# Masked attention with biases added by TensorE and a fused row-minimum pass, and the latent heads' weight products moved into the quantizing stage

## Chip, cores and metric

The kernel runs on one core of a Trainium2 chip. The metric is the device time of one execution in microseconds (us); three executions of the kernel before gave a median of 1398.41 us.

## The reference, cut to what matters

Two layers act on x of 4 x 512 tokens with 512 channels. Layer 0 adds a masked softmax, whose scores are multiplied by the normalised tokens themselves, and then a gated feed-forward network whose operands are scaled to fp8. Layer 1 adds a latent attention with 16 heads and a routed network. The lines that the change touches:

```python
x = x + _L0_xattn_ref(ctx_512, ctx_512, mask_SxS2_bk1, mask_BxS2_bf0, _layernorm(x, axis=-1), ...)
    scores = jnp.einsum('bsh,bth->bst', qp, kp) * scaling
    scores = scores * qc_score
    mask = attn_mask[None, :, :] | key_padding_mask[:, None, :]
    scores = jnp.where(mask, -jnp.inf, scores)
    return jax.nn.softmax(scores, axis=-1)
x = x + _L0_ffn_ref(_layernorm(x, axis=-1), ...)
    w_scale = jnp.max(jnp.abs(Wr), axis=1, keepdims=True) / FP8_MAX
    qw = _fp8(Wr / w_scale)
x = x + _L1_xattn_ref(_layernorm(x, axis=-1), ctx_512, ...)
    q_hk = (hidden_q @ Wq.T).reshape(b, s, H, K)
    q_big = jnp.einsum('bshk,hkq->bshq', q_hk, w_kc_q)
    q_r = jnp.einsum('bshq,hqr->bhsr', q_big, W_qr)
    ctx_lat = jnp.einsum('bhsd,hkd->bshk', ctx_c, w_kc_kv)
    out = ctx_lat.reshape(b, s, H * K) @ Wo.T
x = x + _L1_ffn_ref(_layernorm(x, axis=-1), ...)
```

Of layer 1 the kernel never makes q_hk, q_big or ctx_lat. For every head it multiplies weights first: mid = w_kc_q^T W_qr (128 x 64), a = Wq mid (512 x 64), b = w_kc_kv Wo (128 x 512). These 16 "head products" depend on weights alone.

## The kernel before, in words

The 2048 tokens are 16 tiles of 128 (four to a batch), and the residual stream x_res stays in SBUF through layer 0. `program` runs six stages one behind the other through `stage` (L1802). Each stage is a block in which every engine has its own stream, written out by hand in the order in which it is to run; engines meet through counting semaphores alone. Between two blocks SP clears the semaphores and all engines meet.

1. `stage_masked_attention`, L76 to L299. The masks are turned into f32 biases by ACT. Per tile of 128 tokens: PE multiplies queries by keys (L204); DVE normalises the tile of x (L278), multiplies it with the scaled scores (L284), adds the bias (L287), takes the negated row maximum (L289); ACT takes exp with the row sum (L229); DVE inverts the sum (L270) and adds the softmax to x (L272). `update` of tile n-1 comes behind the maximum of tile n on DVE. POOL adds the two masks of a tile into `both_bias` (L181, 16 times) and gathers the reordered rows of the gate and up weights (L185).
2. `stage_quantize`, L306 to L553. DVE takes the row maxima of the down weights (L497) and of all 22 chunks of the gate and up weights (L499) and makes scales of them. Then three kinds of chunk pass through one pipeline: 22 weight chunks, 16 token tiles, 4 down chunks (each 128 rows). ACT scales a chunk twice (L442, L443), DVE rounds it in two steps (L515, L521), PE transposes it (L490), ACT and DVE in turn copy the result out of PSUM (L473, L400). POOL centres a token tile behind each of the first chunks. ACT makes the tokens' sums (L455) ahead of the weights and their squares (L449) among the down chunks; the token maxima come behind the weights (L528).
3. `stage_quantized_gated`, L556 to L739: the network itself. SP loads here the first two pairs of head weights for the next stage (L793).
4. `stage_prepare_heads`, L805 to L1049. Eight steps, each for a pair of heads and two tiles of tokens: products by PE (mid L956, b L960, a L965), each split into a high part, copied by ACT (L990, L993), and a rest, subtracted by DVE (L1025, L1028). The b parts stay in SBUF as `out_w`; the a parts go to DRAM (`s_a`, L897). In the same steps the tiles of x are normalised (L1035), transposed (L971), split (L998, L1039) and stored (`s_xT`, L901). The statistics of all 16 tiles come first (L1014). POOL's queue stores the rotated keys and values.
5. `stage_latent_attention`, L1052 to L1446, reads `s_a`, `s_xT` and the keys back, and takes `out_w` from SBUF.
6. `stage_routed_experts`, L1453 to the end, is not touched.

The order of the work around the change is the written order of each engine's stream and, for DMAs, the order of issue on a queue. The stages are strict borders: nothing of a later stage starts before every engine has left the one before it, apart from loads that an earlier stage issues.

## Time and profile before

| | |
|---|---|
| runs, median (lowest to highest) | 1398.41 us (1397.34 to 1400.18) |
| profiled execution, its own time | 1393.09 us |
| span of the profiled execution | 1391.3 us |
| PE, DVE, ACT, POOL busy | 80%, 72%, 50%, 32% of the span |
| mean granted TensorE clock | 0.884 of full speed |
| DMA | 141.79 MB, mean 102 GB/s |
| tile loop of the masked attention | 27.9 to 90.4 us |
| quantizing | 92.5 to 215.5 us |
| gated network | 217.5 to 384.5 us |
| preparing the heads | 386.6 to 493.3 us |
| latent attention, routed experts | 493.3 us to the end |

A share of busy time is a mean over stages with different limits, so the table is read with its lower half: the stages follow each other without overlap, and a stage's length is set by whatever ends last inside it. The borders are those at which the engines' work of one stage ends and that of the next begins in the timeline.

### The profile page before, as it was taken

Reading aid. Unit: us, or ns where it says so; the run is one execution under the profiler, and the core shown is the slowest. Engines: PE = TensorE matmul, PEld = TensorE weight load, DVE = VectorE, ACT = ScalarE, POOL = GpSimd, SP = SyncE. Lnnn points to the kernel's source line nnn. Section 1 sums busy time; section 2 is a strip of 40 time slices with the busy share of each in tenths; the row PEclk is TensorE's granted clock in tenths of the full one; section 3 lists DMA queues with packets and bytes.
Section 4 is the critical chain, followed back from the end, with each engine's and each line's share of the span. In section 5 each row is a group of like instructions: output and inputs, shape, how many; then the busy total and the mean of one; then the engine's idle time right before and its main releaser. Section 6 shows DMA issues by size and latency. Waiting matters only on the chain. (4 is left out here: it accounts for less than half of the span.)

```text
span 1391.3 us, 18962 instructions
## 1 busy us (share of the span) xinstructions
PE 1119.1 (80%) x5573; PEld 838.3 (60%) x5573; DVE 996.7 (72%) x1899; ACT 692.5 (50%) x1374; POOL 450.0 (32%) x403
## 2 busy tenths in 40 slices
PE   3422227988667648999999999999999999949998
PEld 1101113444255536788888888888888888737886
DVE  5999965999764427777777777777777777628885
ACT  2247694666423326655565655656555565402221
POOL 3817003454360004333333333334333333300000
PEclk8555557999867759999999999999999999978999
DMA  7401003000069882334334343342433422042101
GB/s 261 131 27 50 0 1 148 0 31 31 31 208 358 268 268 72 96 80 144 92 103 126 77 144 81 106 136 64 141 96 99 137 60 57 1 163 75 38 30 46
DMA packets 70907, 141.79 MB, mean 102 GB/s; under 512 B 8237, under 2 KB 36679, under 8 KB 69575
## 3 DMA queue, kind: packets, MB, share of 16 engines
q1 hardware_dynamic: 67943, 131.20, 30.9%
q0 software_dynamic: 2912, 9.96, 2.2%
q8 instruction: 25, 0.41, 0.1%
q14 instruction: 27, 0.22, 0.1%
HBM read 77.16 MB, written 30.42 MB: 77 GB/s over the span
## 5 line engine op out<-in xcount | busy, mean ns | idle before, releaser
L1251 POOL TENSOR_TENSOR l_prob<-l_prob,l_rinv 128x512 f32<-128x512 f32 x256 | 266.3, 1040 | 497.7 <-DVE l_rinv L1414 497.7
L1373 ACT ACTIVATE l_pT<-l_psp 128x512 fp32r<-128x512 f32 x256 | 153.0, 597 | 239.7 <-PE l_psp L1293 239.6
L1306 PE MATMUL l_psc<-l_pT,l_kv 128*128 128x512 f32 x768 | 240.9, 422 | 0.0
L1422 DVE TENSOR_REDUCE l_nmax<-l_pss 128x1 f32<-128x512 f32 x256 | 174.9, 683 | 63.1 <-PE l_pss L1286 60.4
L1426 DVE TENSOR_TENSOR l_pT<-l_psp,l_pT 128x512 fp32r<-128x512 f32 x256 | 176.7, 690 | 57.5 <-ACT l_pT L1373 56.7
L1321 PE MATMUL l_pso<-out_w,l_cT 128*128 (+1 forms) x768 | 208.9, 396 | 3.1 <-DVE l_acc L1439 3.1
L1378 ACT ACTIVATE l_prob<-l_pss,l_nmax 128x512 f32<-128x512 f32 x256 | 175.4, 685 | 46.1 <-DVE l_nmax L1422 41.0
L1321 PEld LDWEIGHTS l_pso<-out_w,l_cT 128*128 128x128 f32 x768 | 144.0, 188 | 38.7 <-DVE l_acc L1439 4.9
L1293 PE MATMUL l_psp<-ident,l_prob 128*128 128x128 f32 x1024 | 156.2, 275 | 10.4 <-POOL l_prob L1251 10.2
L1286 PE MATMUL l_pss<-l_kst,l_qst 128*128 128x512 f32 x512 | 161.4, 397 | 2.3 <-ACT l_prob L1378 1.2
L1293 PEld LDWEIGHTS l_psp<-ident,l_prob 128*128 128x128 f32 x1024 | 124.3, 140 | 55.8 <-POOL l_prob L1251 27.7
L1306 PEld LDWEIGHTS l_psc<-l_pT,l_kv 128*128 128x128 f32 x768 | 125.7, 190 | 11.2 <-DVE l_pT L1426 0.2
L1286 PEld LDWEIGHTS l_pss<-l_kst,l_qst 128*128 128x128 f32 x512 | 96.8, 190 | 26.5 <-ACT l_prob L1378 2.2
L1270 PE MATMUL l_psqk<-l_xT,l_aw 128*128 128x512 f32 x384 | 101.0, 400 | 1.4 <-DVE l_kpair L1403 1.4
L490 PE MATMUL w_pst<-ident_b,w_q 128*128 128x128 bf16 x196 | 28.3, 308 | 71.8 <-DVE w_q L521 71.8
L1270 PEld LDWEIGHTS l_psqk<-l_xT,l_aw 128*128 128x128 f32 x384 | 73.6, 193 | 18.6 <-DVE l_kpair L1403 2.1
L625 POOL TENSOR_TENSOR g_gate<-g_gate,g_up 128x1408 f32<-128x1408 f32 x16 | 50.9, 3179 | 74.2 <-DVE g_hq L712 61.2
L490 PEld LDWEIGHTS w_pst<-ident_b,w_q 128*128 128x128 bf16 x196 | 17.5, 134 | 82.6 <-DVE w_q L521 82.6
L1432 DVE TENSOR_TENSOR l_cT<-l_psc,l_cT 128x512 fp32r<-128x512 f32 x64 | 44.3, 691 | 31.8 <-ACT l_cT L1385 31.8
L667 PE MATMUL g_psg<-w_guT,tokens_qT 128*128 128x512 bf16 (+1 forms) x192 | 44.5, 385 | 19.3 <-DVE g_gate L717 12.9
L1399 DVE TENSOR_TENSOR l_qst<-l_psqk,l_qst 64x512 fp32r<-64x512 f32 x64 | 44.0, 688 | 20.4 <-ACT l_qst L1351 19.4
L204 PE MATMUL a_pss<-a_kT,a_qT 128*128 128x512 f32 (+1 forms) x32 | 26.5, 947 | 38.0 <-DVE a_z L284 21.9
(197 smaller groups left out, 1827.9 us busy)
## 6 DMA issues: line engine op xcount, KB each, us to landing
l_kst<-l_kpair SPq DMA_DIRECT2D x128, 256.0 KB, 4.4
l_aw<-s_a SPq DMA_DIRECT2D x32, 512.0 KB, 3.2
p_w<-in_head_weights SPq DMA_DIRECT2D x8, 1728.0 KB, 11.2
s_xT<-p_xT SPq DMA_DIRECT2D x16, 512.0 KB, 9.6
l_xT<-s_xT SPq DMA_DIRECT2D x16, 512.0 KB, 7.4
x_res<-in_x SPq DMA_DIRECT2D x4, 1024.0 KB, 12.3
s_x<-x_res SPq DMA_DIRECT2D x4, 1024.0 KB, 4.3
s_a<-p_a SPq DMA_DIRECT2D x8, 512.0 KB, 9.5
```

Of the source, the lines that this page charges most:

```text
L490: ins = pe.transpose(ps_t[:, bank, (k % 8) * P:(k % 8 + 1) * P], q[:, start + k * P:start + (k + 1) * P], ident_b[:])
L625: pool.tensor_tensor(gate[:, m % 3, :], gate[:, m % 3, :], up[:, m % 2, :], ALU.mult).then_inc(prod_done, 1)
L1251: pool.tensor_tensor(prob[:, j % 4, :], prob[:, j % 4, :], rinv[:, j % 4:j % 4 + 1].broadcast_to([P, S]), ALU.mult).then_inc(normed, 1)
L1270: ins = pe.matmul(ps_qk[:], a_w[:, slot, x, c, :], xT[:, c, y, :], start=(c == 0 and m == 0), stop=(c == KC - 1 and m == 2))
L1286: ins = pe.matmul(ps_s[:, j % 2, :], q_st[:, pair % 2, h, t * P:(t + 1) * P], k_st[:, pair % 2, h, x, :], start=(x == 0), stop=(x == 1))
L1293: ins = pe.transpose(ps_p[:, at % 2, c * P:(c + 1) * P], prob[:, at % 4, c * P:(c + 1) * P], ident[:])
L1306: ins = pe.matmul(ps_c[:, slot, :], kv[:, x, c, :], pT[:, slot, y, c, :], start=(c == 0 and m == 0), stop=(c == TPB - 1 and m == 2))
L1321: ins = pe.matmul(ps_o[:], cT[:, slot, x, t * P:(t + 1) * P], w, start=((k, x, y) == products[0]), stop=((k, x, y) == products[-1]))
L1373: act.activation(pT[:, (at // 4) % 2, 0, :, (at % 4) * P:(at % 4 + 1) * P], ps_p[:, at % 2, :].rearrange("p (c n) -> p c n", n=P), ACT.Cop ...
L1378: act.activation(prob[:, j % 4, :], ps_s[:, j % 2, :], ACT.Exp, bias=nmax[:, j % 4:j % 4 + 1], accum_out=rsum[:, j % 4:j % 4 + 1]).then_in ...
L1422: dve.tensor_reduce(nmax[:, j % 4:j % 4 + 1], ps_s[:, j % 2, :], AX_X, ALU.max, negate=True).then_inc(max_done, 1)
L1426: dve.tensor_tensor(pT[:, slot, 1, :, cols], ps_p[:, at % 2, :].rearrange("p (c n) -> p c n", n=P), pT[:, slot, 0, :, cols].bitcast(F32), ...
```

## The change

- **Masked attention.** The two masks become bf16 biases of +1e30, and PE adds them for each tile by two matmuls with a bf16 identity into PSUM (`bias`); POOL's `both_bias` is gone. ACT normalises the tile of x (`normalize`) with a shift that POOL makes. The scaled scores change sign, and one DVE pass (`tensor_tensor_reduce`) adds the bias and takes the row minimum. DVE's update also accumulates the row sum of the new x. ACT takes the squares of 11 tiles here (`square`). The loops are unrolled.
- **Quantizing.** The weight maxima come in groups of 6, 8 and 8 chunks, of which the first stands ahead of the chunks and the others among them; token sums are gone, five squares stand at the start. The down chunks are halved (768 and 640 columns, eight of them, two slots). Among the chunks, at 16 of the 46 places that `head_at` picks, stand the products of one head each: PE at that place and two places later, ACT two and four places later, DVE three and five places later. Weights of a head come in two loads (557 KB for mid and a, 327 KB for b), each with two buffers; the b parts of a head and the a parts of a pair each have one buffer, and go to DRAM (`s_b`, `s_a`, 512 KB a store), all on SP's queue.
- **Preparing.** `stage_prepare` keeps only statistics (per batch), the tiles of x, one after the other, and the keys and values, whose stores move from POOL's queue to SP's.
- **Latent attention.** `out_w` is loaded from `s_b`, by 16 loads of 512 KB, four with each of the first four pairs.

```diff
+            def bias(n):
+                after(pe, max_done, n - 1)
+                pe.matmul(ps_bias[:, n % 2, :], ident_h[:], mask_bias[:, n % TPB, :], start=True, stop=False)
+                pe.matmul(ps_bias[:, n % 2, :], ident_h[:], pad_bias[:, n // TPB, :], start=False, stop=True).then_inc(bias_mm, 1)
...
-                act.activation(prob[:, t % 2, :], z[:, t % 2, :], ACT.Exp, bias=nmax[:, t % 2:t % 2 + 1],
+                act.activation(prob[:, t % 2, :], z[:, t % 2, :], ACT.Exp, scale=-1.0, bias=nmax[:, t % 2:t % 2 + 1],
...
+            def normalize(n):
+                act.wait_ge(shifts, n // TPB + 1)
+                after(act, z_scaled, n - 1)
+                act.activation(xn[:, n % 2, :], x_res[:, n, :], ACT.Identity, bias=shift[:, n:n + 1], scale=rstd[:, n:n + 1]).then_inc(xn_done, 1)
+            def square(n):
+                act.wait_ge(tok_means, n // TPB + 1)
+                after(act, tok_squares, n)
+                act.activation(unread[:], x_res[:, n, :], ACT.Square, bias=tok["neg_mean"][:, n:n + 1], accum_out=tok["sq"][:, n:n + 1]).then_inc(tok_squares, 1)
...
-                dve.scalar_tensor_tensor(tile_or(x_res, n), prob[:, s, :], rinv[:, s:s + 1], tile_or(x_res, n),
-                                         ALU.mult, ALU.add).then_inc(x_done, 1)
+                dve.scalar_tensor_tensor(x_res[:, n, :], prob[:, s, :], rinv[:, s:s + 1], x_res[:, n, :],
+                                         ALU.mult, ALU.add, accum_out=tok["sum"][:, n:n + 1]).then_inc(x_done, 1)
...
-                after(dve, z_scaled, n - 1)
-                dve.tensor_scalar(xn[:, s, :], tile_or(x_res, n), column(mean, n), column(rstd, n),
-                                  ALU.subtract, ALU.mult).then_inc(xn_done, 1)
...
-                dve.scalar_tensor_tensor(z[:, s, :], ps_s[:, s, :], SCALE, xn[:, s, :], ALU.mult, ALU.mult).then_inc(z_scaled, 1)
+                dve.scalar_tensor_tensor(z[:, s, :], ps_s[:, s, :], -SCALE, xn[:, s, :], ALU.mult, ALU.mult).then_inc(z_scaled, 1)
                 dve.wait_ge(z_scaled, n + 1)
-                dve.wait_ge(both_made, n + 1)
-                dve.tensor_tensor(z[:, s, :], z[:, s, :], both_bias[:, t, :], ALU.add).then_inc(z_done, 1)
-                dve.wait_ge(z_done, n + 1)
-                dve.tensor_reduce(nmax[:, s:s + 1], z[:, s, :], AX_X, ALU.max, negate=True).then_inc(max_done, 1)
-                if not isinstance(n, int) or n:
+                dve.tensor_tensor_reduce(z[:, s, :], z[:, s, :], ps_bias[:, s, :], 1.0, 3.0e38, ALU.add, ALU.min, nmax[:, s:s + 1]).then_inc(max_done, 1)
...
-        DOWN = dict(chunks=KC, width=FF, slots=2, seen=N + NT)
+        DOWN = dict(chunks=2 * KC, width=6 * P, slots=2, seen=N + NT)
         KINDS = (WEIGHTS, TOKENS, DOWN)
-        ALL = N + NT + KC
+        ALL = N + NT + 2 * KC
...
+        TOPS = ((0, 6), (6, 14), (14, N))
+        TOPS_AT = {4: 1, 11: 2}
...
+            k = (o - 1) * H // (ALL - 7)
+            return k if 0 <= k < H and (o < 2 or (o - 2) * H // (ALL - 7) < k) else None
...
+            for k in range(H):
+                if k + 2 < H:
+                    sp.wait_ge(b_mm, k + 1)
+                    load_out(k + 2)
+                    sp.wait_ge(a_mm, k + 1)
+                    load_mid(k + 2)
+                sp.wait_ge(b_lo, k + 1)
+                sp.dma_start(scr["b"][k], b_parts[:].rearrange("p a n -> p (a n)").bitcast(F32)).then_inc(b_stored, 16)
+                if k % 2:
+                    sp.wait_ge(a_lo, k // 2 + 1)
+                    sp.dma_start(scr["a"][k // 2], a_parts[:].rearrange("p a c h r -> p (a c h r)").bitcast(F32)).then_inc(a_stored, 16)
...
+            def keep_mid(k):
+                act.wait_ge(mid_mm, k + 1)
+                after(act, a_mm, k - 1)
+                act.activation(mid[:, k % 2, :], ps_m, ACT.Copy).then_inc(mid_done, 1)
+            def keep_out(k):
+                act.wait_ge(b_mm, k + 1)
+                after(act, b_stored, 16 * k)
+                act.activation(b_parts[:, 0, :], ps_b[:, k % 2, :], ACT.Copy).then_inc(b_hi, 1)
+            def keep_queries(i):
+                act.wait_ge(a_mm, 2 * i + 2)
+                after(act, a_stored, 16 * i)
+                act.activation(a_parts[:, 0], ps_a[:], ACT.Copy).then_inc(a_hi, 1)
+            def heads(o):
+                if (k := head_at(o - 2)) is not None:
+                    keep_mid(k)
+                    keep_out(k)
+                if (k := head_at(o - 4)) is not None and k % 2:
+                    keep_queries(k // 2)
...
+            def head_mid(k):
+                pe.wait_ge(mid_loaded[k % 2], 16 * (k // 2 + 1))
+                after(pe, mid_done, k)
+                w = mid_weights[:, k % 2, :]
+                for c in range(QC):
+                    ins = pe.matmul(ps_m, w[:, c * P:(c + 1) * P], w[:, QC * P + c * R:QC * P + (c + 1) * R], start=(c == 0), stop=(c == QC - 1))
+                ins.then_inc(mid_mm, 1)
+            def head_out(k):
+                pe.wait_ge(out_loaded[k % 2], 16 * (k // 2 + 1))
+                after(pe, b_lo, k - 1)
+                pe.matmul(ps_b[:, k % 2, :], out_weights[:, k % 2, :DC], out_weights[:, k % 2, DC:], start=True, stop=True).then_inc(b_mm, 1)
+            def head_queries(k):
+                pe.wait_ge(mid_done, k + 1)
+                if k % 2 == 0:
+                    after(pe, a_lo, k // 2)
+                for c in range(KC):
+                    ins = pe.matmul(ps_a[:, c, k % 2, :], mid_weights[:, k % 2, QC * (P + R) + c * P:QC * (P + R) + (c + 1) * P], mid[:, k % 2, :], start=True, stop=True)
+                ins.then_inc(a_mm, 1)
+            def heads(o):
+                if (k := head_at(o)) is not None:
+                    head_mid(k)
+                    head_out(k)
+                if (k := head_at(o - 2)) is not None:
+                    head_queries(k)
...
+            def keep_out_rest(k):
+                dve.wait_ge(b_hi, k + 1)
+                dve.tensor_tensor(b_parts[:, 1, :], ps_b[:, k % 2, :], b_parts[:, 0, :].bitcast(F32), ALU.subtract).then_inc(b_lo, 1)
...
+                    if kind is WEIGHTS and c in TOPS_AT:
+                        weight_tops(TOPS_AT[c])
+                    if kind is WEIGHTS and c == NT:
+                        token_tops(0)
+                    if kind is WEIGHTS and c == N - 3:
+                        down_tops()
...
+            def load_out(q):
+                for h in range(QUAD * q, QUAD * (q + 1)):
+                    sp.dma_start(out_w[:, h].rearrange("p a n -> p (a n)").bitcast(F32), scr["b"][h]).then_inc(out_loaded[q], 16)
...
+                    if first and p < H // QUAD:
+                        load_out(p)
```

How the streams stand, at three places. In each row the names are the operation's result, then its operands, then the counters that it waits for.

DVE in the masked attention, one tile in its steady order; `a_z` is the product of scores and tile, `a_nmax` the row extreme. Before:

```order
L278 TENSOR_SCALAR a_xn<-x_res,mean,rstd 128x512 [waits a_z_scaled]
L284 SCALAR_TENSOR_TENSOR a_z<-a_pss,a_xn 128x512 [waits a_exp_done,a_score_mm,a_xn_done]
L287 TENSOR_TENSOR a_z<-a_z,a_bothb 128x512 [waits a_both_made,a_z_scaled]
L289 TENSOR_REDUCE a_nmax<-a_z 128x1 [waits a_z_done]
L270 RECIPROCAL a_rinv<-a_rsum 128x1 [waits a_exp_done]
L272 SCALAR_TENSOR_TENSOR x_res<-a_prob,a_rinv,x_res 128x512 [waits a_rinv_done]
```

Now:

```order
L318 SCALAR_TENSOR_TENSOR a_z<-a_pss,a_xn 128x512 [waits a_exp_done,a_score_mm,a_xn_done]
L321 ISA a_z,a_nmax<-a_z,a_psbias 128x512 [waits a_bias_mm,a_z_scaled]
L321 ISA a_nmax 128x1
L307 RECIPROCAL a_rinv<-a_rsum 128x1 [waits a_exp_done]
L309 SCALAR_TENSOR_TENSOR x_res,tok_sum<-a_prob,a_rinv,x_res 128x512 [waits a_rinv_done]
```

Four passes over 128x512 became three: the normalising left the engine, the addition and the maximum are one pass and its small second row, and the update names a second result.

ACT in the quantizing stage, among the weight chunks; `w_bparts` holds a head's b parts, `w_aparts` a pair's a parts. Before:

```order
L442 ACTIVATE w_big<-w_raw,w_inv 128x512 [waits w_rounded]
L443 ACTIVATE w_v<-w_raw,w_inv 128x512
L442 ACTIVATE w_big<-w_raw,w_inv 128x512 [waits w_rounded]
L443 ACTIVATE w_v<-w_raw,w_inv 128x512
L473 ACTIVATE w_guT<-w_pst 128x4x128 [waits w_turned]
```

Now:

```order
L526 ACTIVATE w_big<-w_raw,w_inv 128x512 [waits w_rounded,w_scales]
L527 ACTIVATE w_v<-w_raw,w_inv 128x512
L542 ACTIVATE w_mid<-w_pssmall 128x64 [waits w_a_mm,w_mid_mm]
L547 ACTIVATE w_bparts<-w_psb 128x512 [waits w_b_stored,w_b_mm]
L552 ACTIVATE w_aparts<-w_psa 128x512 [waits w_a_stored,w_a_mm]
L526 ACTIVATE w_big<-w_raw,w_inv 128x512 [waits w_rounded,w_scales]
L527 ACTIVATE w_v<-w_raw,w_inv 128x512
L580 ACTIVATE w_guT<-w_pst 128x4x128 [waits w_turned]
```

Between two chunks now stand copies that wait for PE's product and for the landing of the store before (`w_b_stored`, `w_a_stored`); the next chunk's scaling is behind them.

SP in the quantizing stage; before, its queue had only the scales:

```order
L409 DMA w_scale_rows<-w_scaleT 26x128 [waits w_scaleT_done]
L411 DMA scale_rows<-w_scale_rows 128x3328 [waits w_scale_stored]
L316 UNCONDITIONAL_BRANCH [waits w_rows_loaded]
L1813 UNCONDITIONAL_BRANCH [waits barrier_Pool_Activation_PE_DVE_SP_release]
L1816 ISA x22
```

Now, two heads of it:

```order
L472 DMA w_outweights<-in_head_weights 128x640 [waits w_b_mm]
L469 DMA w_midweights<-in_head_weights 128x1088 [waits w_a_mm]
L484 DMA s_b<-w_bparts 128x1024 [waits w_b_lo]
L472 DMA w_outweights<-in_head_weights 128x640 [waits w_b_mm]
L469 DMA w_midweights<-in_head_weights 128x1088 [waits w_a_mm]
L484 DMA s_b<-w_bparts 128x1024 [waits w_b_lo]
L487 DMA s_a<-w_aparts 128x1024 [waits w_a_lo]
```

A head's store stands behind two loads for the head after next, the second of which waits for this head's last product.

## Rows read from the trace of the kernel before

**Rows 1.** Windows by stretch: span, busy (xcount) of PE, PEld, DVE, ACT, POOL; PEclk, DMA share, GB/s

```profile
27.90:90.40 62.50, 27.35 (x32) 8.43 (x32) 59.81 (x96) 14.75 (x35) 39.34 (x35) 0.58 0.33 94
92.50:215.50 123.00, 28.67 (x197) 17.57 (x197) 99.97 (x121) 94.86 (x172) 29.26 (x22) 0.50 0.04 15
386.60:493.30 106.70, 70.56 (x336) 56.32 (x336) 52.29 (x99) 31.89 (x65) 23.74 (x26) 0.69 0.83 278
493.30:512.00 18.70, 8.48 (x20) 5.56 (x21) 2.07 (x3) 3.06 (x4) 0.00 (x0) 0.59 0.98 298
512.00:600.00 88.00, 77.12 (x382) 59.96 (x381) 61.77 (x122) 53.29 (x120) 35.36 (x34) 0.96 0.37 102
```

**Rows 2.** Timeline of DVE, masked attention, one tile: start, duration, engine, line, operation

```profile
82.32 0.54 DVE L278 TENSOR_SCALAR a_xn<-x_res,mean,rstd 128x512 f32 x1
82.90 0.69 DVE L284 SCALAR_TENSOR_TENSOR a_z<-a_pss,a_xn 128x512 f32<-128x512 f32 x1
83.62 0.69 DVE L287 TENSOR_TENSOR a_z<-a_z,a_bothb 128x512 f32<-128x512 f32 x1
84.35 0.69 DVE L289 TENSOR_REDUCE a_nmax<-a_z 128x1 f32<-128x512 f32 x1
84.95 0.15 DVE L270 RECIPROCAL a_rinv<-a_rsum 128x1 f32<-128x1 f32 x1
85.14 0.75 DVE L272 SCALAR_TENSOR_TENSOR x_res<-a_prob,a_rinv,x_res 128x512 f32 x1
85.81 0.54 DVE L278 TENSOR_SCALAR a_xn<-x_res,mean,rstd 128x512 f32 x1
```

**Rows 3.** Timelines of PE and ACT: a tile's score, its exp, and a square

```profile
80.16 2.07 PE L204 MATMUL a_pss<-a_kT,a_qT 128*128 128x512 f32 x2 [2.49 <-DVE a_z L284]
...
85.07 0.72 ACT L229 ACTIVATE a_prob<-a_z,a_nmax 128x512 f32<-128x512 f32 x1 [2.67 <-DVE a_nmax L289]
...
189.39 0.72 ACT L449 ACTIVATE w_unread<-x_res,w_negmean 128x512 f32<-128x512 f32 x1
```

**Rows 4.** Timelines of DVE, ACT and POOL in the quantizing stage

```profile
92.51 6.02 DVE L497 TENSOR_REDUCE w_top<-w_rawd 128x4 f32<-128x5632 f32 x1 [2.16 <-PEq L1812]
98.45 11.88 DVE L499 TENSOR_REDUCE w_top<-w_raw 128x22 f32<-128x11264 f32 x1
...
142.24 0.41 DVE L400 COPY w_guT<-w_pst 128x512 bf16<-128x512 bf16 x1
142.57 0.67 DVE L515 SCALAR_TENSOR_TENSOR w_v<-w_big,w_v 128x512 f32<-128x512 bf16 x1
143.17 0.68 DVE L521 SCALAR_TENSOR_TENSOR w_q<-w_big,w_v 128x512 bf16<-128x512 bf16 x1
...
188.68 1.62 DVE L515 SCALAR_TENSOR_TENSOR w_v<-w_big,w_v 128x1408 f32<-128x1408 bf16 x1 [1.09 <-ACT w_v L443]
...
212.35 2.93 POOL L430 TENSOR_TENSOR rstd<-w_vareps,w_mhalf 128x16 f32<-128x16 f32 x1 [73.91 <-DVE w_vareps L547]
```

**Rows 5.** Timelines of PE and DVE, preparing the heads: one pair's products

```profile
404.20 2.66 PE L956 MATMUL p_psm<-p_w 128*128 128x64 f32 x12
406.66 3.71 PE L960 MATMUL p_psb<-p_w 128*128 128x512 f32 x4
410.18 1.92 PE L965 MATMUL p_psa<-p_mid,p_w 128*128 128x64 f32 x16
...
409.35 0.69 DVE L1025 TENSOR_TENSOR out_w<-p_psb,out_w 128x512 fp32r<-128x512 f32 x1 [3.23 <-ACT out_w L990]
```

**Rows 6.** DMA issues: KB each, us to landing (median); last row: the stores of s_a

```profile
l_aw<-s_a SPq DMA_DIRECT2D x32, 512.0 KB, 3.2
...
s_xT<-p_xT SPq DMA_DIRECT2D x16, 512.0 KB, 9.6
...
DMA to landing us min/median/max: 2.6/9.5/11.4
```

**Rows 7.** Timeline of DVE, preparing the heads: the statistics of all tiles

```profile
386.62 9.59 DVE L1014 BATCH_NORM_STATS2 p_stats<-x_res 128x6 f32<-128x512 f32 x16 [3.39 <-PEq L1812]
```

More of the change, by code:

```diff
@@ L126, in stage_masked_attention @@
         x_done = sem("a_x_done")
+        shifts = sem("a_shifts")
+        tok_means = sem("a_tok_means")
+        tok_squares = sem("a_tok_squares")
         id_zero = sem("a_id_zero")
         SCALE = float(DC) ** -0.5
-        def batches(eng, tile):
-            for t in range(TPB):
-                tile(t, t, 0)
-            with eng.Fori(1, B) as b:
-                for t in range(TPB):
-                    tile(b * TPB + t, t, b)
         block = ctx.enter_context(nc.Block())
@@ L212, in _ @@
                 pe.matmul(ps_k[:, b % 2, :], wT[:, 1, :], ctxT[:, b * S:(b + 1) * S], start=True, stop=True).then_inc(k_mm, 1)
-            batch(0, False)
-            with pe.Fori(1, B - 1) as b:
-                batch(b, False)
-            batch(B - 1, True)
+            pe.wait_ge(bias_made, 3)
+            bias(0)
+            for b in range(B):
+                batch(b, b == B - 1)
         @block.scalar
@@ L435, in scale_chunk @@
                 if kind is WEIGHTS:
+                    act.wait_ge(scales, 3 + 3 * sum(c >= first for first, _ in TOPS[1:]))
                     src, by, at = raw[:, c, :], inv, c
@@ L466, in _ @@
                         scale_chunk(kind, c + 1)
-                    if kind is DOWN and c < KC:
-                        for n in range(SQUARES[c], SQUARES[c + 1]):
-                            square(n)
+                    if has(kind, c):
+                        heads(kind["seen"] + c)
+                    if kind is TOKENS and c == 1:
+                        keep_scales()
                     k = c - LAG
@@ L544, in _ @@
                         keep_chunk(kind, k, dve.tensor_copy)
-            dve.wait_ge(squared, NT)
+                    if has(kind, c):
+                        heads(kind["seen"] + c)
+            dve.wait_ge(squared, SQUARE_LAG)
             dve.tensor_scalar(var_eps[:], tok_sq[:], 1.0 / D, LN_EPS, ALU.mult, ALU.add).then_inc(var_done, 1)
@@ L864, in stage_prepare_heads @@
         xT_stored = [sem(f"p_xT_stored{s}") for s in range(4)]
-        def steps(eng, step):
-            for i in range(B):
-                step(i, i % 2, i // 2)
-            with eng.Fori(B // 2, HP // 2) as k:
-                step(2 * k, 0, k)
-                step(2 * k + 1, 1, k)
-        def weights(par, h, name, chunks=None):
-            start = 0
-            for key, width in HEAD_WEIGHTS:
-                if key == name:
-                    break
-                start += width
-            a = h_in["w"][:, par, h, start:start + width]
-            return a if chunks is None else a.rearrange("p (c n) -> p c n", c=chunks)
         block = ctx.enter_context(nc.Block())
```

485 lines of the change are left out of this document (244 added, 241 removed).

## The prediction

> **What bounds the kernel now.** The first view is the windows by stage, because the stages do not overlap: a stage is worth what ends last in it. In the masked attention's tile loop DVE is busy 59.81 of 62.50 us and PE 27.35, ACT 14.75 [rows 1]: DVE binds, at 62.5/16 = 3.9 us a tile. The timeline of DVE shows one tile: normalising 0.54, product 0.69, addition 0.69, maximum 0.69, reciprocal 0.15, update 0.75, back to back from 82.32 to 85.81, 3.49 us [rows 2]; the difference to 3.9 is tiles in which a POOL addition runs beside. In the quantizing stage DVE is busy 99.97 and ACT 94.86 of 123.00 us, while the DMA share is 0.04 and PE, at a granted clock of 0.50 (1.2 GHz), does 28.67 us of work [rows 1]: PE and the DMA engines are free there. In preparing the heads it is the other way about: no engine is busy over 70.56 of 106.70 us, DMA share is 0.83 at 278 GB/s [rows 1]. That stage is bound by transfers, and stores of s_xT take 9.6 us to land where the same 512 KB take 3.2 us as a load of s_a [rows 6]. The latent attention starts with 18.70 us at DMA share 0.98, 298 GB/s, and then needs only 0.37 [rows 1].
>
> So the change takes work from an engine that binds (DVE in the masked attention), and moves transfers from a stage that they bind into one where they are nearly absent, but where DVE and ACT, which bind, now have the head copies to make and the landing of stores to wait for.
>
> **Masked attention.** DVE loses the normalising (start to start 0.58) and one of the two passes of 0.72 [rows 2]. Left are product 0.73, fused pass, reciprocal 0.19, update 0.67. No row shows a fused pass with a second result row. One pass is 0.69, two passes as now are 1.41; I take 0.85, near one pass, since the second row holds one element a partition. That is about 2.45 us a tile of DVE. ACT has per tile the normalising, exp and a square, the two known at 0.72 each and an accumulator read [rows 3], about 2.4 in all. PE has a score of 2.07 in two rows [rows 3], a quarter of the next batch's queries (the same shape, 0.5) and the two bias products; a bf16 pass over 512 columns is four of the quantizing stage's 128-column transposes, 28.67/197 = 0.146 each [rows 1], so 0.58, two 1.16. That is 3.7 at 1.2 GHz, more than DVE's share, and half of it at 2.4 GHz. The stretches before were granted 0.50 to 0.96 [rows 1], and which this loop gets no row tells; at 0.75, between them, PE needs 2.5. I take 2.7 a tile: 43 instead of 62.5, **-19** (bounds -24 with nothing of the hand-overs seen; -10 if the fused pass costs two passes, -3 if PE stays at 0.50).
>
> The update's second result is a place where the Trainium skill speaks against the change. The row shows 0.75 for the update, whose two wide operands lie in SBUF in f32, and 0.69 for the product, one of whose operands lies in PSUM [rows 2]: no halving without an accumulator. The Vector Engine (DVE) Microarchitecture Reference, in "Points that are easy to get wrong", says that such an instruction with two SBUF sources that are not bf16 "halves throughput", with no read port left for reading the accumulator back; no run here shows it with one. It is a rival below, worked from rows.
>
> **Quantizing.** Before the first shift DVE has maxima of 6.02 and 11.88 us [rows 4], 18 us, and some 2 of scales and first scaling. Now the first group is 6/22 of 11.88 = 3.2 plus scales 0.7; ACT's five squares (0.72 each [rows 3] and a read of the sum, 4.3) and the first scaling lie beside it: 5.5 us to the first shift. The rest returns to DVE among the weight chunks. There DVE has 22 shifts and 22 roundings at 0.60 (26.5) and 11 copies at 0.34 (3.7) [rows 4], about 5 for shifts beside POOL, two groups of maxima 16/22 x 11.88 + 1.4 = 10, token maxima of half the tiles 8/22 x 11.88 = 4.3, the down maxima 6.0 + 0.7, and 13 subtractions for heads at 0.61 (8) [rows 5]: 64 us. With 3 us of waits, 67.
>
> The token maxima's second half and the new scales, with the pipeline's emptying, are 6.8. Then the tokens: DVE and ACT need about 31 us for 16 tiles and their heads. But here the **store loop** can bind. The b parts have one buffer: ACT's copy for head k waits for the landing of head k-1's store. A loop is copy 0.6, subtraction 0.69 [rows 5], issue, and landing. A 512 KB store of s_a landed in 2.6 us at best, 9.5 in the middle of a crowded stage, and a load took 3.2 [rows 6]. The store's rows stand behind a 557 KB load on the same queue, which at 298 GB/s [rows 1] is 1.9 us of transfer, partly done by then. I take 4.6 for the landing, near the uncrowded rows since the stage's DMA share was 0.04: a loop of 5.9 us. Heads stand at steps 1, 4, 6, 9, 11, 14, ... of 46, one in 2.4 steps; among the weights 9 loops are 53 us and fit under 67, among the tokens 7 loops are 41, of which 39 after overlap. A second reading gives the same: a head moves 557 + 327 + 512 + 256 = 1652 KB, at 298 GB/s 5.5 us. PE at 1.2 GHz needs (2.66 + 3.71 + 1.92)/2 = 4.15 a head [rows 5] plus 2.4 chunks of 28.67/42 = 0.68 [rows 1]: 5.8, again the same, but beside the loop.
>
> Down: eight halves with two slots. A whole shift is 1.62 [rows 4], a half 0.8; a half passes ACT's scaling (two of 0.8), shift, rounding, and frees its slot only then: 0.2 + 1.55 + 0.8 + 0.8 = 3.35 us, 27 in all, plus 2 to empty. The end, POOL's 2.93 power [rows 4] and the out scale, is 3.4 as before. Sum: 5.5 + 67 + 6.8 + 39 + 27 + 2 + 3.4 = 151 against 123: **+28**.
>
> **Gated network.** It loses 3.5 MB of head loads, which lay beside PE's work; counted at nothing.
>
> **Preparing.** It loses six pair loads of 1728 KB, eight stores of 512 KB, and the products. What it still moves is 16 x 512 KB of xT, 8 x 512 KB of keys and values, 1.5 MB for the rotated-key weights: 14.1 MB, at 298 GB/s [rows 1] 47 us. Ahead of the first store lie statistics of half the tiles (half of 9.59 [rows 7]), their sums, POOL's power and the first tile, some 8 us. Engines need less: DVE 9.6 + 16 x (0.5 + 0.61) + 12 = 40. So 55 against 106.7: **-51** (-43 if the stores keep their 278 GB/s and the stage ends in an unhidden tail, -57 if the lead lies under the transfers).
>
> **Latent attention.** 16 loads of 512 KB, 8.4 MB at 298 GB/s is 28 us of transfer, spread over four pairs at a DMA share of 0.37 [rows 1]: hidden. The first four stand on SP's queue ahead of the first move of keys; 7 us of transfer there may delay a pair by a little: **+1** (0 to +6).
>
> **Sum.** -19 + 28 - 51 + 1 = -41 on 1393.09. The profiled execution was 5.3 us faster than the median of the runs, so 1398.4 - 41 = **1357 us** for the median.
>
> **Rivals.**
> - *The heads are hidden.* Stores land in 2.6 us, the loop is 3.9 and never waits, PE's granted clock rises, and DVE's order alone counts: the quantizing stage is 5.5 + 64 + 6.8 + 31 + 22 + 5 = 134, +11, and the whole 1340. For it: the DMA share of 0.04. Against: one buffer for the b parts, and 5.5 us of transfer a head.
> - *Load, product and store go in turn.* A pair of weight buffers is refilled only when a's product is done, and the copies that free PSUM stand on ACT behind scaling that waits for DVE. With PE staying at 1.2 GHz a head needs about 7.7 us (5.8 of PE and 1.9 for the load's remainder); nine are 69 us, seven 54. The tokens then last 54 and the weights 69 plus waits: about 172, +49, the whole 1378.
> - *The store loop at the crowded landing* ends on the other side. If a store of 512 KB, split over the queue with the loads, lands in 9.5 us as the middle of s_a's did [rows 6], a loop is 10.8 us; 15 of them are 162, with 8 ahead of the first store and 35 of down and end behind the last: 205, +82. The whole is 82 - 19 - 51 + 1 = +13, 1411. It decides from a landing of about 8.7 us on (15 x 10 + 43 = 193, +70). Against: those stores ran at a DMA share of 0.83.
> - *The accumulating update runs at half rate.* Its 0.53 of streaming (512 columns at the 0.54 of the normalising [rows 2]) comes twice: 16 x 0.53 = 8.5 us, the whole 1366. The page named above gives this rule.
>
> **How the numbers follow.** The forecast (1343 to 1368, the half-rate update's neighbours aside) has 0.47; the heads hidden (1322 to 1343) 0.23; in turn (1368 to 1392) 0.17; the update at half rate 0.06, inside the forecast's range; the crowded store loop (1396 to 1420) 0.05; 0.02 remain for less than 1322. A range from 1326 to 1384 leaves out about 0.02 + 0.05 below and 0.07 + 0.05 above, which is 0.19. A measurement of this kernel can tell 0.2%, about 2.8 us, from no change. Faster by more than that 0.94, within it 0.02, slower 0.04: all cases but the crowded loop are below 1395.6, and a fifth of that case lies below 1401.2.
>
> **What would show it.** Right: DVE's tile in the masked attention at about 2.7 us and that stage's loop ending near 71 us; a fused pass of 0.7 to 0.9; the quantizing stage about 151 us long, with ACT's copy of the b parts waiting for the landing of `s_b` among the tokens, stores landing in 4 to 5 us; the preparing stage about 55 us at a DMA share over 0.8. Wrong: waits of ACT for `s_b` over 8 us a head (the slower rival), none at all (the hidden one), PE as the one waited for by ACT's copies (in turn), an update of 1.2 us without POOL beside it (half rate), or a preparing stage over 65 us, whose stores then land late though less is moved.

## The result, and the profile after

The changed kernel takes 1380.97 us (median of four runs, 1380.38 to 1381.40), the kernel before beside it 1397.88 us: a ratio of 0.9879 with an interval of 0.9861 to 0.9896, about 17 us less. Forecast were 41 us less, to 1357. The profiled executions differ by 12.7 us of span (1391.3 and 1378.6), and the stages, each from its start to the start of the next, show where it went:

| stage | before | after | difference | forecast |
|---|---|---|---|---|
| masked attention, with its start | 92.5 | 66.0 | -26.5 | -19 |
| quantizing | 125.0 | 185.0 | +60.0 | +28 |
| gated network | 169.1 | 168.3 | -0.8 | 0 |
| preparing | 106.7 | 60.6 | -46.1 | -51 |
| latent attention and experts | 898.0 | 898.7 | +0.7 | +1 |

The windows of the changed kernel by stage; columns as in [rows 1]:

```profile
22.00:64.00 42.00, 24.88 (x66) 8.96 (x65) 37.64 (x109) 31.48 (x71) 25.71 (x30) 0.95 0.63 197
66.00:248.30 182.30, 93.75 (x453) 68.71 (x453) 115.28 (x162) 91.40 (x166) 25.25 (x22) 0.57 0.48 157
...
419.30:479.90 60.60, 19.99 (x80) 14.31 (x80) 38.84 (x81) 14.63 (x25) 20.90 (x21) 0.53 0.80 245
428.90:472.80 43.90, 17.80 (x73) 12.52 (x71) 29.82 (x58) 14.03 (x24) 11.65 (x11) 0.54 0.92 278
479.90:498.00 18.10, 8.10 (x18) 5.12 (x18) 2.07 (x3) 3.06 (x4) 0.00 (x0) 0.59 0.97 298
```

The masked attention still has DVE as its busiest engine, 37.64 of 42.00 us, with ACT next at 31.48; PE was granted a clock of 0.95 in this stretch, 0.58 in the one before [rows 1]. In the quantizing stage no engine is busy for more than 115 of 182 us, and the DMA share of 0.48 leaves room: nothing is full, so something is waited for in turn. Preparing moves its data at the rate of before, 278 GB/s, for 43.9 of the stage's 60.6 us; ahead of that lie 9.6 us and behind it 7.1.

One tile of the masked attention on DVE, to be laid beside [rows 2]:

```profile
50.22 0.75 DVE L309 SCALAR_TENSOR_TENSOR x_res<-a_prob,a_rinv,x_res 128x512 f32<-128x512 f32 x1
50.90 0.08 DVE L309 DVE_READ_ACCUMULATOR x_res<-a_prob,a_rinv,x_res 128x1 f32 x1
50.92 0.69 DVE L318 SCALAR_TENSOR_TENSOR a_z<-a_pss,a_xn 128x512 f32<-128x512 f32 x1
51.64 0.69 DVE L321 CUSTOM_DVE_ANT_0 a_z<-a_z,a_psbias 128x512 f32<-128x512 f32 x1
52.26 0.08 DVE L321 DVE_READ_ACCUMULATOR2_ANT a_nmax<- 128x1 f32 x1
52.26 0.16 DVE L307 RECIPROCAL a_rinv<-a_rsum 128x1 f32<-128x1 f32 x1
52.45 0.75 DVE L309 SCALAR_TENSOR_TENSOR x_res<-a_prob,a_rinv,x_res 128x512 f32<-128x512 f32 x1
```

From update to update it is 52.45 - 50.22 = 2.23 us, without a gap. The fused pass takes 0.69, what one of the two passes took, and the read of its accumulator (0.08) starts when the next instruction does.

In the quantizing stage the table of waits (who waited for what: us in total, times, longest) has one row that stands out besides POOL's last instruction. The second part shows how long the 16 stores of s_b took from issue to landing:

```profile
POOL rstd L513 <- DVE w_vareps L719: 123.0, 1, 123.0
ACT w_bparts L547 <- DMA s_b<-w_bparts: 58.3, 11, 7.3
...
DMA to landing us min/median/max: 2.6/5.3/7.8
```

ACT stands 58.3 us before its copy of the b parts, eleven times, until a store of s_b has landed; DVE, whose shifts need ACT's scaling, runs dry in that time. One turn, from one copy of b parts to the next that waits (the turn of the third head), on the timelines of ACT, SP, DVE and PE:

```profile
96.49 0.60 ACT L547 ACTIVATE w_bparts<-w_psb 128x512 fp32r<-128x512 f32 x1 [5.65 <-DMA s_b<-w_bparts]
107.58 0.60 ACT L547 ACTIVATE w_bparts<-w_psb 128x512 fp32r<-128x512 f32 x1 [4.70 <-DMA s_b<-w_bparts]
...
98.44 0.33 SPq L487 DMA_DIRECT2D s_a<-w_aparts  x1
98.81 0.43 SPq L472 DMA_DIRECT2D w_outweights<-in_head_weights  x1
100.52 0.33 SPq L469 DMA_DIRECT2D w_midweights<-in_head_weights  x1
100.90 0.43 SPq L484 DMA_DIRECT2D s_b<-w_bparts  x1
...
97.12 0.69 DVE L662 TENSOR_TENSOR w_bparts<-w_psb,w_bparts 128x512 fp32r<-128x512 f32 x1 [4.67 <-ACT w_bparts L547]
...
98.55 1.94 PE L602 MATMUL w_psa<-w_mid,w_midweights 128*128 128x64 f32 x8 [7.26 <-DVE w_aparts L666]
```

The b parts are complete at 97.81, but their store is issued at 100.90. It stands on SP's queue behind the load of the head after next (L469), which may start only when PE has read the old weights: PE's a product, 98.55 to 100.49. That product had waited for DVE's subtraction of the pair before, which had waited for ACT's copies, which had waited for the landing. So the turn closes through all of them: landing at 96.49, copies and subtractions until 98.5, product 1.94, issue behind the load 0.4, landing 6.7 us later, at 107.58: 11.1 us. From the first copy (77.86) to the last (227.61) the mean of 15 turns is 9.98 us. Over all 16 heads, 25.7 us lie between the end of a subtraction and the issue of its store; seven heads have no such delay, the other nine 1.7 to 3.5 us each.

### The profile page after: what moved, and what is told of

Read it like the earlier page. It is cut to its first block and busy times, and to the rows that moved or that the text cites. A ratio compares the mean times of both kernels' runs of the same rounds, so it can differ in the third digit from the quotient of the medians.

```text
span 1378.6 us, 19052 instructions
## 1 busy us (share of the span) xinstructions
PE 1134.0 (82%) x5589; PEld 849.2 (62%) x5605; DVE 971.2 (70%) x1922; ACT 690.4 (50%) x1367; POOL 422.9 (31%) x390
## 5 line engine op out<-in xcount | busy, mean ns | idle before, releaser
L1405 PE MATMUL l_pso<-l_outw,l_cT 128*128 (+1 forms) x768 | 207.6, 394 | 3.1 <-DVE l_acc L1523 3.1
L1405 PEld LDWEIGHTS l_pso<-l_outw,l_cT 128*128 128x128 f32 x768 | 143.8, 188 | 38.1 <-DVE l_acc L1523 4.8
L1375 PEld LDWEIGHTS l_psp<-ident,l_prob 128*128 128x128 f32 x1024 | 125.0, 141 | 56.1 <-POOL l_prob L1333 27.8
L631 PE MATMUL w_pst<-ident_b,w_q 128*128 128x128 bf16 x196 | 25.0, 282 | 56.5 <-DVE w_q L688 46.9
L1523 DVE TENSOR_TENSOR l_acc<-l_pso,l_acc 128x512 f32<-128x512 f32 x64 | 43.6, 681 | 14.2 <-PE l_pso L1405 14.2
```

The costliest lines, as they stand in the source:

```text
L1375: ins = pe.transpose(ps_p[:, at % 2, c * P:(c + 1) * P], prob[:, at % 4, c * P:(c + 1) * P], ident[:])
L1405: ins = pe.matmul(ps_o[:], cT[:, slot, x, t * P:(t + 1) * P], w, start=((k, x, y) == products[0]), stop=((k, x, y) == products[-1]))
```

## Experiments

The theories were: 1, the single buffer is the wait; 2, the store is late by its place on SP's queue, behind the a product; 3, the volume of a head's products and transfers binds. Ratios are to the kernel before on the same chip. Differences to the changed kernel are between medians taken on several chips, on which the kernel before had medians of 1397.37 to 1399.26 us, so a difference of 2 us says nothing. The length of the quantizing stage is taken from its first DMA issue to the out scale, 182.3 us in the changed kernel; the expectations take it to the start of the next stage, some 3 us more (185).

**Two buffers.**

```diff
-        b_parts = sb("w_bparts", [P, 2, D], F32R)
+        b_parts = sb("w_bparts", [P, 2, 2, D], F32R)
...
-                after(act, b_stored, 16 * k)
+                after(act, b_stored[k % 2], 16 * (k // 2))
...
```

> The only edit: the b parts of a head have two buffers, so ACT's copy waits for the store of the head before last. In the changed kernel ACT waits 58.3 us for landings of s_b, and the quantizing stage lasts 185 us (66.0 to 251.0). Theory 1, the single buffer is the wait: ACT's wait falls under 15 us, the stage to about 140 to 150, the whole to about 1340. Theory 2, the store is late because SP issues it behind a load that waits for the a product: one head of slack covers a part only; the wait stays at 25 to 35 us, the stage near 160, the whole near 1357. Theory 3, PE's products and the transfers of a head bind by their volume: the stage stays over 170, the whole over 1366.

1350.46 us, ratio 0.9649 (0.9631 to 0.9667): 30 us off the changed kernel. No wait for s_b is left among the rows; the next ones are these:

```profile
PEld w_pssmall L590 <- DMA w_midweights<-in_head_weights: 14.4, 9, 3.6
...
ACT w_bparts L548 <- PE w_psb L596: 13.4, 9, 1.6
...
PE w_pssmall L590 <- DMA w_midweights<-in_head_weights: 12.4, 9, 3.4
```

The stage lasts 66.5 to 217.4, 150.9 us. The wait goes as theory 1 has it, and theory 3 falls; but the time lies halfway between theory 1's 1340 and theory 2's 1357. PE's wait for weights that are loaded late stays: 12.4 us, where the changed kernel had 10.0.

**The store first.**

```diff
+                sp.wait_ge(b_lo, k + 1)
+                sp.dma_start(scr["b"][k], ...).then_inc(b_stored, 16)
                 if k + 2 < H:
                     sp.wait_ge(b_mm, k + 1)
                     load_out(k + 2)
                     sp.wait_ge(a_mm, k + 1)
                     load_mid(k + 2)
-                sp.wait_ge(b_lo, k + 1)
-                sp.dma_start(scr["b"][k], ...).then_inc(b_stored, 16)
```

> The only edit: SP issues the store of a head's b parts ahead of the two loads for the head after next; still one buffer. Theory 1: issue comes some 3 us earlier for about half of the heads, the landing of 4 to 5 us is still waited for: 15 to 25 us off the stage, the whole near 1360. Theory 2: most of the wait goes, the whole near 1340. Theory 3: nothing gained, and loads come later, so PE waits for weights: 1375 to 1390.

1364.26 us, ratio 0.9761 (0.9741 to 0.9781), 17 less than the changed kernel. The same wait is now

```profile
ACT w_bparts L547 <- DMA s_b<-w_bparts: 20.4, 10, 2.9
...
PE w_pssmall L589 <- DMA w_midweights<-in_head_weights: 15.6, 8, 4.0
```

20.4 instead of 58.3, with one buffer still: about two thirds of the wait went. Two things changed with the order. From the subtraction's end to the issue the 16 stores lose 5.7 us in place of 25.7, and the stores, no longer issued right behind a 544 KB load, land in 3.5 us in the median in place of 5.3:

```profile
DMA to landing us min/median/max: 2.6/3.5/7.4
```

What is left of the wait is the landing. PE's wait for the loads that now come later rose from 10.0 to 15.6 us. The time is theory 1's (near 1360), not theory 2's 1340.

**Both.** Two buffers and the store first:

> Two buffers and the store first. Theories 1 and 2: no wait for s_b left to speak of, the stage 135 to 145, the whole about 1335 to 1340. Theory 3: over 1366.

1357.68 us, ratio 0.9710 (0.9694 to 0.9726): a miss for the expectation, and 7 us worse than two buffers alone. PE's wait for mid and a weights is 14.2 us here, 12.4 with two buffers, so that row gives only 2 of the 7; the stage lasts 157.3 in place of 150.9. With two buffers no wait for the store is left that its early issue could shorten, and the loads stand behind it. That their delay makes up the other 5 us is likely, not shown.

**The traffic without the wait.**

```diff
-                sp.dma_start(scr["b"][k], b_parts[:]...).then_inc(b_stored, 16)
+                sp.dma_start(scr["b"][k], d["head_weights"][k // 2][:, :2 * D]).then_inc(b_stored, 16)
...
-                after(act, b_stored, 16 * k)
+                after(act, b_lo, k)
```

> The b parts are computed but not stored: the store to s_b takes other data of the same size from DRAM, at the same place of SP's queue, and ACT's copy waits only for DVE's subtraction of the head before. The traffic is at least that of the changed kernel. Theories 1 and 2: as without the wait, the stage 135 to 145, the whole 1335 to 1342. Theory 3, volume binds: the stage over 165, the whole over 1362.

1352.02 us in its one run, the stage 152.6. This version leaves out the b parts in DRAM, so it shows a time and is no kernel to use. As many bytes on the same queue, without ACT's wait for the landing, give what two buffers give. So the volume is not what cost the changed kernel its time, and a third buffer can hardly bring more. The forecast of 1335 to 1342 was too low: something else holds the stage near 151.

**The store between the two loads**, one buffer:

```diff
                     load_out(k + 2)
+                sp.wait_ge(b_lo, k + 1)
+                sp.dma_start(scr["b"][k], ...).then_inc(b_stored, 16)
+                if k + 2 < H:
                     sp.wait_ge(a_mm, k + 1)
                     load_mid(k + 2)
```

> The changed kernel, one buffer, the store of the b parts between the two loads on SP's queue: behind the load that waits for the b product, ahead of the one that waits for the a product. If the wait for the a product is what makes the stores late: as with the store first, 1360 to 1366, with PE waiting less for weights. If it is the 512 KB landing beside a load that counts: 1370 to 1378.

1362.08 us, ratio 0.9736 (0.9694 to 0.9777), the wait for s_b 27.7 us, inside the first expectation. With the other load still ahead of the store, 6.8 us lie between subtractions and issues in place of 25.7, so it is the wait for the a product that made most stores late. The landing fell with it, to 3.5 us in the median; the two shares of the gain are not told apart, since both go back to the load that waits for the a product.

**The a product one place earlier, one buffer.** Places are those of `heads(o)`, on PE, ACT and DVE alike; the copy of mid, which the a product reads, moves with it:

```diff
-                if (k := head_at(o - 2)) is not None:
+                if (k := head_at(o - 1)) is not None:
                     head_queries(k)
...
-                if (k := head_at(o - 2)) is not None:
+                if (k := head_at(o - 1)) is not None:
                     keep_mid(k)
+                if (k := head_at(o - 2)) is not None:
                     keep_out(k)
-                if (k := head_at(o - 4)) is not None and k % 2:
+                if (k := head_at(o - 3)) is not None and k % 2:
                     keep_queries(k // 2)
...
-                if (k := head_at(o - 5)) is not None and k % 2:
+                if (k := head_at(o - 4)) is not None and k % 2:
                     keep_queries_rest(k // 2)
```

> The changed kernel with one buffer for the b parts; only the a product and its copies stand one place earlier. The load of mid and a weights, and behind it on SP's queue the store of the b parts, are then issued earlier. If the wait for the a product made the stores late: as with the store issued first, 1358 to 1366, ACT's wait for s_b near 20 to 28 us. If the early a product helps only where two buffers let ACT run on: 1372 to 1381.

1353.14 us, ratio 0.9667 (0.9634 to 0.9700): better than expected, 28 less than the changed kernel without a byte of memory. The wait for s_b and the first of the others:

```profile
ACT w_bparts L547 <- DMA s_b<-w_bparts: 17.5, 9, 3.6
...
PE w_psa L603 <- DVE w_aparts L667: 10.9, 3, 9.9
```

An earlier a product serves both ends of the turn: the load for the head after next starts earlier, and the store behind it on the queue does too. The order on the queue is that of the changed kernel, and yet only 1.1 us of delay is left between subtractions and issues, PE has no wait for mid and a weights left among its rows, and the stores land in 2.7 us in the median:

```profile
DMA to landing us min/median/max: 2.6/2.7/6.7
```

So the store's place behind the load costs little in itself; it costs where that load has to wait.

**Both: early a product and two buffers.**

> Two buffers for the b parts as before, and the a product one place earlier on PE, with its copies one place earlier on ACT and DVE, so that the load of mid and a weights, which waits for it on SP's queue, starts earlier. With two buffers alone the stage lasts 154 us and PE waits 12.4 us for those loads. If the late load is what holds the token chunks now: PE's wait falls under 6 us, the stage to 147 to 150, the whole 1343 to 1347. If it is ACT's copies behind PE (13.4 us of waits for the b product): no change, 1349 to 1353. Rival: ACT and PE wait earlier for each other, 1355 to 1365.

1339.94 us, ratio 0.9576 (0.9535 to 0.9616), the fastest version here: 41 less than the changed kernel and 59 less than the one before, and 3 below the lower end of what was expected. The stage lasts 143.3 us, and the late loads are nearly gone:

```profile
PE w_pssmall L591 <- DMA w_midweights<-in_head_weights: 2.2, 3, 1.7
```

**The fused pass undone.**

```diff
-                dve.tensor_tensor_reduce(z[:, s, :], z[:, s, :], ps_bias[:, s, :], 1.0, 3.0e38, ALU.add, ALU.min, nmax[:, s:s + 1]).then_inc(max_done, 1)
+                dve.tensor_tensor(z[:, s, :], z[:, s, :], ps_bias[:, s, :], ALU.add).then_inc(z_done, 1)
+                dve.wait_ge(z_done, n + 1)
+                dve.tensor_reduce(nmax[:, s:s + 1], z[:, s, :], AX_X, ALU.min).then_inc(max_done, 1)
```

> The changed kernel with the fused pass undone alone: addition of the bias from PSUM and the row minimum are two DVE passes again. In the changed kernel a tile takes 2.20 us and DVE has no gaps. If DVE's order is what binds a tile: 16 x 0.72 = 11.5 us more, 1392 to 1393. If PE's score and bias products (1.9 us a tile at a granted clock of 0.95) or ACT (2.1 us) bind as well: 5 to 8 us more. Rival: a longer tile lets PE's granted clock fall, the scores become 2.07 long and the whole is over 1400.

1389.38 us, ratio 0.9930 (0.9911 to 0.9950): 8 more by the medians, and 11.3 by the spans of the profiled executions, where the quantizing stage starts at 76.5 in place of 66.0. From update to update a tile now takes 53.09 - 50.18 = 2.91 us in place of 2.23:

```profile
50.18 0.75 DVE L310 SCALAR_TENSOR_TENSOR x_res<-a_prob,a_rinv,x_res 128x512 f32<-128x512 f32 x1
...
53.09 0.75 DVE L310 SCALAR_TENSOR_TENSOR x_res<-a_prob,a_rinv,x_res 128x512 f32<-128x512 f32 x1
```

So in the stage itself DVE's order sets the tile: 10.5 us of the 16 x 0.72 = 11.5. The whole, at 1389.38, came out under the 1392 to 1393 expected for that, near the upper end of the second expectation. ACT is close behind DVE in the changed kernel: busy 16.21 us against DVE's 18.40 in the 19 us from 26 to 45.

**The bias by POOL**, and no bias products on PE:

```diff
+                pool.tensor_tensor(both_bias[:, n % TPB, :], mask_bias[:, n % TPB, :], pad_bias[:, n // TPB, :], ALU.add).then_inc(both_made, 1)
...
-                    if n + 1 < NT:
-                        bias(n + 1)
...
-                dve.tensor_tensor_reduce(z[:, s, :], z[:, s, :], ps_bias[:, s, :], ...)
+                dve.tensor_tensor_reduce(z[:, s, :], z[:, s, :], both_bias[:, t, :], ...)
```

> The changed kernel, but POOL adds the two masks of a tile into SBUF as before, and PE makes no bias products; the fused pass reads SBUF. If POOL's additions slow DVE beside them as in the kernel before (update 1.2 in place of 0.75): about 0.45 x 16 = 7 us more, 1386 to 1390. If the gain was PE's higher granted clock, which goes without the bias products: scores 2.07 in place of 1.02, but still behind DVE's 2.2 us: 0 to 8 us more. If neither: 1381, no change.

1398.75 us, ratio 0.9998 (0.9976 to 1.0021): 18 more, a miss for all three. The quantizing stage starts at 84.2. DVE, PE and POOL:

```profile
53.33 0.74 DVE L317 CUSTOM_DVE_ANT_0 a_z<-a_z,a_bothb 128x512 f32<-128x512 f32 x1 [0.75 <-POOL a_bothb L185]
...
49.38 1.91 PE L225 MATMUL a_pss<-a_kT,a_qT 128*128 128x512 f32 x2
...
48.46 1.17 POOL L185 TENSOR_TENSOR a_bothb<-a_maskb,a_padb 128x512 f32<-128x512 bf16 x1
49.79 0.97 POOL L205 DMA_INDIRECT w_raw<-in_L_ffn_w_gate,w_idx  x1 [0.16 <-issue]
51.06 0.95 POOL L205 DMA_INDIRECT w_raw<-in_L_ffn_w_gate,w_idx  x1 [0.30 <-issue]
52.02 1.17 POOL L185 TENSOR_TENSOR a_bothb<-a_maskb,a_padb 128x512 f32<-128x512 bf16 x1
```

POOL needs 52.02 - 48.46 = 3.56 us for an addition and two gathers, more than DVE's 2.2, and DVE waits for it. DVE's update, 1.20 us in the median in the kernel before, takes 0.75 in the median here, so a slowed update is not it. But part of the scores are slow, too (1.91 in place of 1.02), so the two explanations were run apart:

**The bias by POOL, with PE's bias products kept.** The same, but PE makes the products, which nothing reads, and DVE waits for both.

> The changed kernel, POOL adding the masks into SBUF for the fused pass as in the run with the bias by POOL, but PE makes its bias products all the same (nobody uses them), and DVE waits for both. If POOL's chain of an addition and two gathers a tile (1.2 and about 2.5 us) set the tile there: the same 16 to 20 us more than the changed kernel, 1396 to 1401, with scores near 1.0 us. If it was PE's lower granted clock (scores 1.9 in place of 1.0): most comes back, 1381 to 1388.

1399.82 us, ratio 1.0027 (1.0004 to 1.0049), the quantizing stage's start at 85.2, as expected of POOL's chain. Most scores are short again (10 of 16 took 1.0 to 1.2 us), and the time is not:

```profile
53.32 1.02 PE L234 MATMUL a_pss<-a_kT,a_qT 128*128 128x512 f32 x2
...
54.22 0.71 DVE L333 CUSTOM_DVE_ANT_0 a_z<-a_z,a_bothb 128x512 f32<-128x512 f32 x1 [0.78 <-POOL a_bothb L188]
```

PE's clock came back only in part: 0.82 from 20 to 64 us, after 0.68 with no bias products. What settles it is whom DVE waits for in the two runs, with the bias products left out (first two lines) and kept (last three):

```profile
DVE a_z L314 <- ACT a_xn L265: 7.6, 4, 2.6
DVE a_z L317 <- POOL a_bothb L185: 6.6, 5, 2.0
...
ACT a_unread L286 <- POOL tok_negmean L198: 11.2, 3, 4.9
DVE a_z L329 <- ACT a_xn L280: 7.6, 4, 2.6
DVE a_z L333 <- POOL a_bothb L188: 6.4, 5, 2.1
```

The waits are the same in both, and none of DVE's is for PE's scores. DVE waits for POOL's sums, and for ACT's normalised tile, which stands behind a square that waits for the token means that POOL makes in the same chain. So it is POOL's chain that cost the 18 us, not PE's clock.

## Why the prediction was wrong

The direction came out; the gain was less than half of the one forecast. That the time lies inside the stated range is luck: the 32 us that the quantizing stage took beyond its forecast would alone have put it at 1389, above the 1384 where the range ends. The masked attention, which gained 7.5 us more than forecast, did most to bring it back. Step by step:

- **The step that failed is the store loop**, the turn of the one buffer for the b parts. The prediction put it at 5.9 us: copy, subtraction, issue at once, landing 4.6; so it could bind among the tokens alone, and would fit under DVE's work among the weights. Measured were 9.98 us a turn, 61 us more over the 15 turns. Of these, 26 lie between the end of the subtraction and the issue of the store, which the prediction put at nothing: SP's queue is in order, and ahead of the store stands a load that waits for PE's a product, which itself waits, through DVE and ACT, for the landing before. Another 23 lie between copy and subtraction, where DVE is at other work, and 13 between issue and next copy, where the landing was 5.3 in the median. Not all of this is loss: with two buffers, where nothing waits for a landing, a turn still takes 7.85 us. It is the 2.13 above that, 15 times, that make the 32 us missing.
- **Where it shows.** Weights from the first shift to the token maxima took 84.2 us (71.5 to 155.6) for 67 forecast, the tokens to the first down shift 53.8 (162.2 to 216.0) for 39. That is 17 + 15 = 32, the difference between +60 and +28. Two experiments show the loop as the cause: the second buffer alone gave 30 us back, the earlier a product alone 28.
- **The rest of that stage was right in part.** In the changed kernel the start was 5.4 us from the first maxima to the first shift (5.5 forecast), the token maxima and scales 6.5 (6.8), the eight halves 28.8 (29). With two buffers the weights take 67.5 us, as forecast. That the whole stage then lasts 150.9 us for 151 is partly luck: the tokens take 41.8, and the forecast's 39 was the length of store loops, which no longer bind there; for DVE and ACT alone it had 31. With the a product early, too, they take 37.0.
- **PE's price of a head was too low.** The a row of [rows 5], 1.92 us for a pair, was read as one at 1.2 GHz like the two above it. Its stretch, 410.1 to 412.2, was granted 0.97, theirs 0.50. In the changed kernel the a product of one head takes 1.94 us at 98.55, in a stretch granted 0.50. With that the 5.8 us of PE a head become about 6.8 (an estimate: (2.66 + 3.71)/2 + 1.94 + 1.6). It entered no sum but that of the rival "in turn", yet it is part of the way that the prediction left out. The 1652 KB of a head's transfers mix two units; in one unit they are 1671, which changes nothing.
- **The rivals.** Nearest in time was "load, product and store go in turn", 1378 for 1381, and its chain comes nearest to the one found; but it took its 7.7 us a head from PE and the load's remainder, and saw neither the store behind the load nor the landing in the same turn. The crowded store loop had 10.8 us a head by a landing of 9.5 that never came (7.8 at most). A turn nearly as long came about by another cause, and the stage stayed under its 205: 12 us to the first copy, 150 for 15 turns, 21 behind the last, where 35 had been set. None of the signs named for being wrong appeared: ACT's waits for `s_b` were 7.3 us at most, and ACT's copies waited 4.3 us in all for PE. Only the stage's length gave it away.
- **The masked attention gained more**, 26.5 for 19. The forecast took 2.7 us a tile because PE at a middle clock would need 2.5; the granted clock was 0.95, and DVE's own 2.2 us, less than the 2.45 forecast, set the tile. The fused pass at 0.69 lay at its lower bound, not at 0.85; undoing it cost the stage 10.5 us of the 11.5 expected. And the additions on POOL, which the prediction read only as a slow-down of DVE beside them, were part of a bound of their own: with them back and everything else changed, the stage gains 7 to 8 us of the 26.5.
- **The accumulating update** did not run at half rate: 0.75 before without an accumulator in the tile of [rows 2] (1.20 in the median of all tiles), 0.75 now with one, and 0.08 for its read under the next instruction. The Trainium skill's Vector Engine (DVE) Microarchitecture Reference, in "Points that are easy to get wrong", says that such an instruction with two SBUF sources that are not bf16 "halves throughput"; here the rows differ from it, and the measurement decides.
- **Preparing** gained 46 for 51. The volume was right (14.84 MB for 14.1), the rate was the 278 GB/s of before and not 298, and the 43.9 us at that rate moved 12.2 MB of it. The lead was 9.6 us for 8; missing was the tail of 7.1 us from the end of the last issue to the next stage's first load.
- **Latent attention** +0.7 for +1: no instruction is listed as waiting for the 16 loads, which landed in 7.2 us in the median.

What stays open: what holds the stage at 143 us in the fastest version. Its largest remaining waits on the way are ACT's for the mid products (23.9 us) and PE's for DVE's a parts (10.8, of which 10.0 at once); no run took them away. Two stretches of that version are near a limit of their own: among the weights DVE is busy 58.7 of 64.8 us, and among the tokens, 37.0 us, the DMA share is 0.89 at 308 GB/s, so the volume, which did not bind in the changed kernel, may bind there. No run tests it.

## What to carry to other kernels

A buffer's turn is priced by following the whole way back to itself, every queue included: a DMA in an in-order queue is as late as the wait of whatever stands ahead of it, even where the two share no data. Where no engine is full and one wait is long, moving a producer one place earlier can give nearly as much as a second buffer (28 and 30 us here), and both together more than either (41); reordering a queue for a wait that a second buffer has already removed can cost time (7 us). When work leaves an engine, ask what else the engine could not do meanwhile: here POOL's sixteen additions, behind which its gathers and token means stand, cost 18 us in the runs, the DVE pass that was fused away 8 to 11. And a row's duration holds for the clock that its own stretch was granted: read that clock before halving or doubling.

## What the runs showed of the hardware

The fused DVE pass over two operands with a row minimum (128x512, f32, one operand in PSUM) took 0.69 us, the same as an addition alone, and its accumulator read of 0.08 starts together with the next instruction. DVE's update of two f32 operands in SBUF took 0.75 us with an accumulator (all 16 tiles between 0.75 and 0.81); without one it took 0.75 at best and 1.20 in the median, in a loop where POOL added masks beside it. A 512 KB store to DRAM landed in 2.6 to 7.8 us (5.3 in the median) behind loads on the same queue at a DMA share of 0.48, and in 2.7 in the median in the version with the early a product alone. An addition on POOL (128x512, bf16 to f32) took 1.17 us, an indirect gather 0.94 to 1.44 with 0.16 to 0.3 ahead of it. PE was granted 0.95 in the masked attention of the changed kernel; with POOL's additions setting the tile it was granted 0.82, 0.88 and 0.69 in three stretches with the bias products, and 0.64, 0.74 and 0.69 without them. A score took 1.02 to 1.12 us between 26 and 45 us in the changed kernel, a stretch granted 1.00, and 2.07 to 2.08 at 26 and 30 us in the version with the bias by POOL, whose stretch from 26 to 45 was granted 0.64.
